# Graph attention: Wq and Wk loaded on a second queue, and the first scaling of x shared by two engines

**Profiler page.** How to read it: one execution, slowest core, us unless ns; L and a number is a source line. 1 busy time by engine, 2 the same in 40 slices (tenths; PEclk the granted TensorE clock), 3 DMA queues, 4 the chain that set the end, 5 groups by cost and what they waited for, 6 DMA issues and landing times.

```text
span 728.3 us, 12402 instructions
## 1 busy us (share of the span) xinstructions
PE 722.6 (99%) x4022; PEld 397.0 (55%) x4022; DVE 281.1 (39%) x650; ACT 473.8 (65%) x623; POOL 282.8 (39%) x153
## 2 busy tenths in 40 slices
PE   8999999999999999999999999999999999999998
PEld 6675545555555555555455554555555555555456
DVE  6977153222433222333322234323233333223551
ACT  5877936766656776566677666577755666866660
POOL 2551804444224444233444432344442344443320
PEclk9999999999999999999999999999999999999999
DMA  7213978676757765466765666676654677656592
GB/s 255 81 63 73 188 159 167 111 134 145 133 122 158 151 126 128 107 137 144 158 144 103 136 134 132 143 153 126 136 128 106 143 158 158 112 122 134 105 179 67
DMA packets 289241, 97.61 MB, mean 134 GB/s; under 512 B 272064, under 2 KB 285120, under 8 KB 289216
## 3 DMA queue, kind: packets, MB, share of 16 engines
q1 hardware_dynamic: 289216, 97.30, 63.4%
HBM read 25.95 MB, written 4.19 MB: 41 GB/s over the span
## 4 chain that ended last, share of the span: by engine, by line
PE 98%; DMA 1%; ACT 0%; SPq 0%; DVE 0%; issue 0%
PE score_ps L957 43%; PE acc_ps L1010 29%; PE acc_ps L1011 15%; PE acc_ps L991 3%; PE score_ps L971 3%; PE g_ps L950 2%; PE g_ps L904 1%; DMA p_hi<-in_Wk 1%; PE acc_ps L1007 0%; PE acc_ps L1008 0%; PE score_ps L939 0%; PE acc_ps L1042 0%; ACT hT_hi L478 0%; SPq L359 0%; ACT a_hi L473 0%; ACT score L487 0%
## 5 line engine op out<-in xcount | busy, mean ns | idle before, releaser
L400 POOL TENSOR_TENSOR p_lo<-score,p_hi 128x1024 f16<-128x1024 f32 x120 | 255.7, 2131 | 377.9 <-ACT p_hi L525 377.3
L1010 PE MATMUL acc_ps<-vv,pT 128*128 128x512 f16 x992 | 324.0, 379 | 0.0
L518 ACT ACTIVATE score<-score,exp_bias,a_norm 128x1024 f32<-128x1024 f32 x128 | 157.5, 1230 | 188.9 <-DVE exp_bias L717 186.6
L1011 PE MATMUL acc_ps<-vv,pT 128*128 128x256 f16 x1024 | 279.1, 273 | 0.0
L1010 PEld LDWEIGHTS acc_ps<-vv,pT 128*128 128x128 f16 x992 | 97.0, 98 | 117.1
L691 DVE CUSTOM_DVE_ANT_0 score<-score_ps,edge_bias 128x1024 f32<-128x1024 f32 (+1 forms) x32 | 38.0, 1190 | 299.2 <-PE score_ps L957 162.4
L691 DVE CUSTOM_DVE_ANT_0 score<-score_ps,edge_bias,row_max 128x1024 f32<-128x1024 f32 (+1 forms) x104 | 125.5, 1210 | 61.6 <-PE score_ps L957 52.8
L957 PE MATMUL score_ps<-hT_lo,gT_hi 128*128 128x512 f16 x480 | 142.8, 379 | 0.0
L957 PE MATMUL score_ps<-hT_hi,gT_hi 128*128 128x512 f16 x480 | 142.8, 379 | 0.0
L957 PE MATMUL score_ps<-hT_hi,gT_lo 128*128 128x512 f16 x480 | 142.8, 379 | 0.0
L525 ACT ACTIVATE p_hi<-score 128x1024 f16<-128x1024 f32 x128 | 135.3, 1057 | 10.7 <-ACT score L518 8.2
(11 more groups left out here) (107 smaller groups left out, 352.3 us busy)
## 6 DMA issues: line engine op xcount, KB each, us to landing
edges<-in_adjT SPq DMA_DIRECT2D x32, 512.0 KB, 3.7
x_res<-in_x SPq DMA_DIRECT2D x32, 128.0 KB, 2.3
out<-y SPq DMA_DIRECT2D x32, 128.0 KB, 2.3
pT<-in_x SPq DMA_DIRECT2D x7, 512.0 KB, 6.6
pT<-p_hi SPq DMA_TRANSPOSE x128, 3.3
pT<-p_lo SPq DMA_TRANSPOSE x128, 3.3
pT<-in_x SPq DMA_DIRECT2D x2, 256.0 KB, 2.9
p_hi<-in_Wq SPq DMA_DIRECT2D x1, 256.0 KB, 3.6
```

The costliest lines, as they stand in the source:

```text
L400: pool.tensor_tensor(piece(p_lo, g), piece(score(i, par), g), piece(p_hi, g), ALU.subtract).then_inc(lo_ready, 1)
L518: act.activation(piece(score(i, par), g), piece(score(i, par), g), ACT.Exp, bias=exp_bias[:, par:par + 1], scale=a_norm[:, 0:1], accum_out ...
L1010: pe.matmul(acc(par), pT[:, par, 0, c, :], vv[:, c, :], start=(c == 0), stop=False)
L1011: last = pe.matmul(acc(par)[:, 0:D], pT[:, par, 1, c, :], vv[:, c, 0:D], start=False, stop=(c == CHUNKS - 1))
```

**Timings so far.**

| what | value |
| --- | --- |
| time, median of 3 runs | 730.25 us (730.24 to 730.71) |
| the profiled execution's own time, and its span | 730.1 us, 728.3 us |
| TensorE busy | 722.6 us (99% of the span), granted clock 1.000 |
| VectorE, ScalarE, GpSimd busy | 281.1, 473.8, 282.8 us |
| TensorE's share of the chain that ended last | 98% |
| issue of x's first half, of Wq, of Wk, of Wv | 0.73, 1.74, 2.25, 2.76 us |
| median from issue to landing: x's halves (256 KB), Wq, Wk, Wv | 2.9, 3.6, 4.5, 4.7 us |
| square of Wk with the read of its sum | 6.81 to 7.53 us |
| std of group 0 on ScalarE (L442) | 6.11 to 6.39 us |
| four steps of rstd on VectorE (L650 to L655) | 6.42 to 7.21 us |
| norm of A and its reciprocal (L823, L826) | 8.38 to 8.79 us |
| transposes of group 0 (L890), end | 9.98 us |

**Task.**

```python
# x (4096, 256) f32, adj (4096, 4096) bool, Wq, Wk, Wv (256, 256) f32
h = jnp.maximum(_layernorm(x, axis=-1), 0.0)
q = h @ Wq.T
k = h @ Wk.T
v = h @ Wv.T
mask = adj.T
scores = jnp.where(mask, q @ k.T, -1e30)
attn = jax.nn.softmax(scores, axis=1)
attn = jnp.where(mask, attn, 0.0)
out = x + attn @ v
```

**Patch.** Wq and Wk are issued on ScalarE's queue, ahead of its table load, while SyncE issues x's two halves; a partition now gets two neighbouring rows of a weight, 2 KB in one piece, instead of rows p and p + 128, 1 KB each (the sums over the rows of Wq and Wk don't depend on which rows share a partition, as both use the same order). SyncE waits for x's first group before it issues Wv and all later loads. ScalarE makes group 0's std after both squares and not between them. VectorE makes the norm of A and its reciprocal ahead of the scaling of x, and scales chunks 0 and 1; GpSimd scales chunks 2 and 3 after these two are done, and TensorE's transposes wait accordingly.

```diff
 (sync)
             for first, loaded in ((0, x_half_loaded), (HALF, x_loaded[0])):
                 sp.dma_start(x_in[:, first:first + HALF, :], x_chunks[:, first:first + HALF, :]).then_inc(loaded, 16)
-            sp.dma_start(wq[:, :, :], Wq.rearrange("(c p) d -> p c d", p=P)).then_inc(wq_loaded, 16)
-            sp.dma_start(wk[:, :, :], Wk.rearrange("(c p) d -> p c d", p=P)).then_inc(wk_loaded, 16)
+            sp.wait_ge(x_loaded[0], 16)
             sp.dma_start(wv[:, :, :], Wv.rearrange("(c p) d -> p c d", p=P)).then_inc(wv_loaded, 16)
             load_x(1)
 (gpsimd)
+            wait_alone(pool, rstd_ready, 1)
+            wait_alone(pool, xn_dve_ready, HALF)
+            for c in range(HALF, XG):
+                pool.tensor_scalar(x_in[:, c, :], x_in[:, c, :], mean_var[:, c, 0:1], rstd[:, c:c + 1],
+                                   ALU.subtract, ALU.mult).then_inc(xn_pool_ready, 1)
+
             pool.wait_ge(wv_norm_ready, 1)
...
-            pool.wait_ge(xn_dve_ready, XG + HALF)
+            pool.wait_ge(xn_dve_ready, XG)
 (scalar)
+            act.dma_start(wq[:, :, :], Wq.rearrange("(p c) d -> p c d", c=KC)).then_inc(wq_loaded, 16)
+            act.dma_start(wk[:, :, :], Wk.rearrange("(p c) d -> p c d", c=KC)).then_inc(wk_loaded, 16)
             act.preload_act_table(ACT.Sqrt)
             act.wait_ge(consts_ready, 1)
             act.wait_ge(wq_loaded, 16)
             act.activation(squares[0], wq[:, :, :], ACT.Square, accum_out=w_sumsq[:, 0:1]).then_inc(squared, 1)
-            batch_std(0)
             act.wait_ge(wk_loaded, 16)
             act.activation(squares[1], wk[:, :, :], ACT.Square, accum_out=w_sumsq[:, 1:2]).then_inc(squared, 1)
+            batch_std(0)
             act.wait_ge(totals_ready, 1)
             act.activation(w_norms[:, :], total_ps[:, 0:2], ACT.Sqrt).then_inc(w_norms_ready, 1)
 (vector)
             group_stats(0)
             batch_rstd(0)
-            dve.wait_ge(rstd_ready, 1)
-            normalise_chunk(0)
-            normalise_chunk(1)
             dve.wait_ge(w_norms_ready, 1)
             dve.tensor_scalar(a_norm[:, :], w_norms[:, 0:1], w_norms[:, 1:2], LEAST_NORM, ALU.mult, ALU.max
                               ).then_inc(a_norm_ready, 1)
             dve.wait_ge(a_norm_ready, 1)
             dve.reciprocal(inv_a_norm[:, :], a_norm[:, :]).then_inc(inv_a_ready, 1)
-            normalise_chunk(2)
-            normalise_chunk(3)
+            dve.wait_ge(rstd_ready, 1)
+            for c in range(HALF):
+                normalise_chunk(c)
             dve.wait_ge(inv_a_ready, 1)
 (tensor)
                 for c in range(XG):
-                    pe.wait_ge(xn_dve_ready, c + 1)
+                    if c < HALF:
+                        pe.wait_ge(xn_dve_ready, c + 1)
+                    else:
+                        pe.wait_ge(xn_pool_ready, c - HALF + 1)
...
                 if g == 1:
-                    pe.wait_ge(xn_dve_ready, XG + HALF)
+                    pe.wait_ge(xn_dve_ready, XG)
```

More of the change, by code:

```diff
@@ L194, in attention_layer @@
         xn_dve_ready = sem("xn_dve_ready")
+        xn_pool_ready = sem("xn_pool_ready")
         xT_half_ready = sem("xT_half_ready")
```

**Effect.** Change in run time: +0.3%.

The changed kernel takes 732.52 us (median of 10 runs, 732.07 to 732.98) against 730.26 us before (730.05 to 731.48); the ratio is 1.003, with a 95% interval of 1.0022 to 1.0038. It is slower by 2.3 us.

A forecast was written before the change was run, and what follows sets the result against it. It took one chain from Wk's landing to the first scores as the bound: 0.7 us gained at the norm, given back at the transposes, +0.3 to +0.6 us less some 0.2 for VectorE's lighter queue; predicted 730.5 us, range 729.4 to 731.7.

The forecast's parts named there:

- What bounds the start, and that it passes to the end: First 12 us: one chain from Wk's landing at 6.79 us bounds the first scores (12.20 us); shifts pass through nearly whole.
- The loads and the norm of A: Start: Wk at 5.4 us, x's second half at 5.0; 1/norm at about 8.1 instead of 8.79 us, gaining 0.7 us.
- The wait put ahead of Wv and of the later x: Loads at the start: Wv and later x come 2.5 us later but in time.
- the size of GpSimd's operation: Scaling of chunks 2 and 3: 0.7 to 0.9 us per 256 columns, the pair ending near 10.4 us.
- strongest way to a slower kernel: GpSimd's scaling: time doubles with columns, 1.2 us each, pair ends at 11.2 us, kernel 731.7 us; chance of slower 0.11.
- from the pair's end to ScalarE's second hT_hi: After GpSimd's pair ends near 10.4 us: transposes, then ScalarE's second hT_hi at about 10.7 instead of 10.12 us.
- VectorE's lighter queue: Stretch ahead of the first scores: VectorE has less to do, which takes some 0.2 us off the sum.

**Why the prediction was wrong.**

The prediction said 730.5 us (729.4 to 731.7), no change to speak of; the kernel took 732.52 us.

**The main cause.** GpSimd took 2.43 us, 1.22 us each, to scale its two chunks (128 rows and 256 f32 columns of x each), where VectorE takes 0.72 us for two, and it started only when VectorE had done its own two. The last scaled chunk came at 11.49 instead of 9.43 us. TensorE transposes all four chunks ahead of the first projection, so everything waited for it. With all four chunks back on VectorE and the rest of the change kept, the kernel took 730.21 us, as before (730.08 us beside it). The kernel before with GpSimd's share alone put in took 731.42 us.

**The sum, by what was measured.** The time at full clock follows the end of the four transposes of the first group. The five kernels of this table ran on one chip:

| kernel | transposes end | time |
| --- | --- | --- |
| before | 9.98 us | 730.08 us |
| changed, but VectorE scales all four chunks | 10.16 us | 730.21 us |
| changed, but GpSimd starts without waiting for VectorE | 11.23 us | 731.27 us |
| before, with GpSimd's share alone | 11.41 us | 731.42 us |
| changed, with products of constants in TensorE's gaps | 12.03 us | 732.05 us |

Each us of delay there is nearly a us at the end. So some 1.8 of the 2.3 us are the late chunk (732.05 against 730.26 us; 2.0 us against the 730.08 us on that chip), and 0.5 us at the median are the clock. Of the late chunk's price, 1.3 us come with GpSimd's share itself, and 0.6 us more with the new loads and the norm put ahead, by which GpSimd started at 9.10 and not 8.49 us.

**What bounds the start, and that it passes to the end: right.** The prediction said that a shift of the first scores passes through nearly whole. The profiled executions differ by 2.78 us at the first product with Wv and by 2.8 us in their spans.

**The loads and the norm of A: near in time, with the wrong chain.** The prediction had Wk at 5.4 us, x's second half at 5.0 us, and the reciprocal of the norm at 8.1 us, by a chain from Wk's landing. Wk's square began at 5.02 us and x's second half landed at 5.59 us, so they came the other way round. The norms of Wq and Wk were ready at 7.17 us, but VectorE came to them only at about 7.9 us, when it had made rstd, the scale of each row, from x's second half. The reciprocal ended at 8.22 us, 0.57 us and not 0.7 us ahead of before; that this is near the forecast is partly luck. The wait put ahead of Wv and of the later x cost nothing, as forecast. The gain was worth nothing even without GpSimd, since the scaling had been put behind the norm: with VectorE alone, chunk 3 was done at 9.66 instead of 9.43 us.

**The step that failed: the size of GpSimd's operation.** The prediction took 0.7 to 0.9 us for 256 columns, from 0.6 us for 128, and had the pair end near 10.4 us. It assumed a fixed cost that no row showed. The operation on 128 columns took 605 ns and the one on 256 columns 1218 ns: between these two the time doubles with the columns, almost without a fixed part (the first has one operand per partition, the second two). This term was 0.6 to 1.0 us too small over the pair, and the start was 9.06 and not 8.8 us, of which 0.19 us passed from VectorE's end to GpSimd's start. The forecast itself named this as its strongest way to a slower kernel, with 1.2 us each and 731.7 us; no row at hand spoke for the smaller figure that it took instead. The Trainium skill, "GPSIMD Engine Reference", section 4.1 Engine selection, says of elementwise work that one-input operations run at roughly line rate on GpSimd; here the one-input operation took 1.22 us where the same operation on VectorE took 0.40 us, and the measurement decides.

**Two smaller terms behind the pair.** At full clock a pair done at 11.54 us gave 732.05 us, so by a us for a us I estimate about 730.9 us, and not 730.5 us, for a pair done at 10.4 us. The prediction allowed 0.3 us from the pair's end to ScalarE's second hT_hi, its f16 copy of the turned chunks 2 and 3; it was 0.52 us with the clock at 1.00 (11.54 to 12.06 us). It also took off 0.2 us for VectorE's lighter queue, for which it had no row: from the start of the second hT_hi to the first scores it took 2.14 us with two scalings on VectorE and 2.13 us with all four, so nothing was gained.

**The step that was missing: TensorE's clock.** The prediction had nothing on it. While TensorE waited for GpSimd it was busy 0.36 to 0.45 of the time from 9 to 12 us, the granted clock fell from 1.00 to 0.50 (1.2 GHz) at about 11.5 us, and 12 matmuls of the first projection took 2.57 instead of 1.31 us. The Trainium skill, "TensorE: Matmul & The Clock Gate", Part 1, What's actually happening, describes two states, 1.2 and 2.4 GHz, between which activity decides; the trace agrees as to the two levels, with 0.50 and 1.00. With products of constants put into the gaps the clock stayed at 1.00 and the kernel took 732.05 instead of 732.52 us. In three of ten executions of the changed kernel the clock stayed up by itself, and they took 732.07 to 732.10 us; in the other seven its fall cost 0.3 to 0.9 us. Without the fall the time would still have lain above the forecast's range, by 0.35 us.

**What stays open.** Why an f32 TENSOR_SCALAR costs 4.2 to 4.8 ns per column on GpSimd (1074 and 1218 ns for 256), while one from uint8 to bf16 with constants costs 1.02 ns (1046 ns for 1024 columns), was not found; the per-partition operands explain only 0.15 us of 1.22 us. Reading f32 alone is not it either: GpSimd's subtraction of two inputs that writes f16 from f32 took 2.08 ns per column (2131 ns for 1024). Why the clock fell in seven executions and not in three is open too: with GpSimd's share alone TensorE was busy 0.67 and 0.23 of the time from 9 to 11 us, and the clock stayed at 1.00.

**What to carry to other kernels.**

Work moved to an idle engine must be priced by that engine's own rows for the same type and width, scaled with the width unless a row shows a fixed part; sharing helps only if the slower engine's part ends ahead of what the faster one would have needed alone. An operand that one in-order engine waits for ahead of all that follows costs its delay in full, whatever was won at another operand of the same stage. An order of work that costs nothing beside a fast engine can cost its whole delay ahead of a slow one. Where a change lengthens TensorE's waits, add the price of a clock that may fall, and look at several executions before giving it a size, as a single profile may show its worst case.

**What the runs showed of the hardware.**

GpSimd's f32 scaling of 256 columns took 1.22 us with per-partition operands and 1.07 us with constants, and 1.34 us for the one that ran while VectorE scaled x too, whose own two operations went from 0.72 to 0.79 us together. With x issued on one queue and Wq and Wk, in 2 KB pieces, on another, the transfers moved 391 and 371 GB/s from 3 to 5 us, against 334 and 250 GB/s with all on one queue and 1 KB pieces; Wk landed 3.8 instead of 4.5 us after its issue, and x's halves 3.9 instead of 2.9 us (median), the second one at 5.59 us, after Wk. TensorE's mean granted clock was below 1.000 in seven of ten executions of one and the same program, and, of the kernel before, in two of 29 (0.998 and 732.21 us in one of them, 0.999 and 730.02 us in the other).
